# Pacing embedding gathers by the steps of a recurrent layer, and moving two of them ahead of it

**Profile.** The page is one execution under the profiler, slowest core; times in us unless marked ns, Lnnn a source line. Parts: engine busy times, 40 slices in busy tenths (PEclk is TensorE's granted clock), DMA queues, the critical chain, the costliest instruction groups (busy, mean ns, idle before and its releaser), DMA issues.

```text
span 1119.3 us, 14057 instructions
## 1 busy us (share of the span) xinstructions
PE 986.7 (88%) x5010; PEld 437.1 (39%) x5010; DVE 651.3 (58%) x1126; ACT 485.8 (43%) x695; POOL 378.8 (34%) x373
## 2 busy tenths in 40 slices
PE   1577877899999997996899999888899999999996
PEld 0122222233333222321222222222377777777774
DVE  5133233566666676674778989878874434343341
ACT  0134333455555554552455566678542112121212
POOL 6777777777772477773003000000000000000000
PEclk9988888899999998998999899989999999999998
DMA  6998899997795699999453333223202211112110
GB/s 101 97 79 100 70 70 93 77 105 121 108 104 97 109 100 139 99 95 93 134 175 107 91 99 90 82 75 89 74 9 72 80 40 60 59 40 80 40 45 0
DMA packets 46019, 95.10 MB, mean 85 GB/s; under 512 B 14542, under 2 KB 18058, under 8 KB 45964
## 3 DMA queue, kind: packets, MB, share of 16 engines
q0 software_dynamic: 11520, 23.62, 33.3%
q1 hardware_dynamic: 34444, 70.77, 20.1%
HBM read 77.83 MB, written 15.86 MB: 84 GB/s over the span
## 4 chain that ended last, share of the span: by engine, by line
PE 75%; DVE 8%; DMA 6%; SPq 5%; ACT 4%; issue 1%; DVEq 0%; ACTq 0%
PE ps L634 20%; PE ps L530 19%; PE ps L559 9%; PE ps L568 8%; PE ps L533 7%; DMA xs<-layer_h_T 5%; PE ps L664 4%; PE ps L487 2%; DVE r L977 2%; DVE r L980 2%; ACT r L746 2%; PE ps L640 2%; PE ps L539 2%; SPq L322 1%; SPq L323 1%
## 5 line engine op out<-in xcount | busy, mean ns | idle before, releaser
L423 POOL DMA_INDIRECT ring<-in_emb_item,ids_ok x312 | 314.1, 1007 | 103.9 <-issue 92.1
L977 DVE SCALAR_TENSOR_TENSOR r<-ps,bhh,r 128x512 f32<-128x512 f32 x120 | 90.0, 750 | 260.7 <-PE ps L568 259.0
L530 PE MATMUL ps<-XH,wx 128*64 128x512 f32 x432 | 127.0, 717 | 32.3 <-ACT XH L716 30.6
L736 ACT ACTIVATE r<-ps,brz 128x512 f32<-128x512 f32 x120 | 82.5, 687 | 167.9 <-PE ps L559 167.9
L559 PE MATMUL ps<-h,wh 64*64 64x512 f32 x928 | 131.8, 618 | 22.1 <-DVE h L991 22.1
L530 PE MATMUL ps<-xs,wx 128*64 128x512 f32 x480 | 125.1, 645 | 27.7 <-DMA xs<-layer_h_T 20.6
L634 PE MATMUL ps<-x_hi,w_lo 128*128 128x512 f32 x330 | 130.5, 395 | 0.0
L634 PE MATMUL ps<-x_hi,w_hi 128*128 128x512 f32 x330 | 128.6, 390 | 0.0
L634 PE MATMUL ps<-x_lo,w_hi 128*128 128x512 f32 x330 | 128.4, 389 | 0.0
L568 PE MATMUL ps<-h,wh 64*64 64x512 f32 x464 | 120.6, 597 | 0.0
L746 ACT ACTIVATE r<-r,bih 128x512 f32<-128x512 f32 x120 | 86.5, 721 | 40.8 <-DVE r L980 40.6
(11 more groups left out here) (145 smaller groups left out, 1173.4 us busy)
## 6 DMA issues: line engine op xcount, KB each, us to landing
xs<-layer_h_T SPq DMA_DIRECT2D x232, 128.0 KB, 2.8
layer_h_T<-h SPq DMA_DIRECT2D x60, 256.0 KB, 7.1
w1r<-in_w SPq DMA_DIRECT2D x16, 960.0 KB, 4.9
ring<-in_emb_item,ids_ok POOLq DMA_INDIRECT x312, 7.1
act_rows<-small_ids SPq DMA_DIRECT2D x28, 128.0 KB, 8.4
w2r<-in_w SPq DMA_DIRECT2D x17, 128.0 KB, 2.2
E<-in_emb_item,ids_ok POOLq DMA_INDIRECT x32, 7.6
xs<-h SPq DMA_DIRECT2D x4, 128.0 KB, 2.6
```

The costliest lines, as they stand in the source:

```text
L423: pool.indirect_dma_start(dst, None, table, bass.IndirectOffsetOnAxis(ap=idx.bitcast(U32), axis=0)).then_inc(done, 16)
L530: nc.tensor.matmul(ps_rz(q, bank)[rows, :], wx[l][:, f, gate, :], x[f], start=True, stop=False, skip_group_check=True)
L736: nc.scalar.activation(r[:, c, :], ps_rz(q, 0), ACT.Sigmoid, bias=brz[:, l, 0:1]).then_inc(s_r[c], 1)
L977: V.scalar_tensor_tensor(r[:, c, :], ps[:, PS_HN, :], bhh[:, l, 2:3], r[:, c, :], ALU.add, ALU.mult)\
```

**Timings so far.**

| what | value |
|---|---|
| time, median of 3 runs | 1129.42 us (1126.0 to 1132.55) |
| the profiled execution | 1121.29 us |
| its span | 1119.3 us |
| TensorE busy | 986.7 us, 88% of the span |
| VectorE busy | 651.3 us, 58% |
| GpSimd busy | 378.8 us, 34% |
| chain that ended last | TensorE 75%, VectorE 8%, DMA 6%, SyncE's queue 5% |

**Computes.**

```python
pooled = jnp.max(emb_item[past_interactions], axis=1)          # 10 columns of ids
e_item, e_city, e_last = emb_item[item_id], emb_city[city], emb_item[last_item]
e_lci, e_cp = emb_item[last_click_item], emb_cp[city_platform]
...
sess = jnp.concatenate([emb_item[past_interactions_sess], emb_act[past_actions_sess]], axis=2)
sess = _bigru_layer(sess, gru_wih0, gru_whh0, gru_bih0, gru_bhh0)   # 30 steps, both directions
sess = _bigru_layer(sess, gru_wih1, gru_whh1, gru_bih1, gru_bhh1)
pooled_sess = jnp.max(sess, axis=1)
...
x = _bn(concat, bn_g, bn_b)
h = jax.nn.relu(x @ w1.T + b1)
...
h = jax.nn.relu(_bn(h, bn_g, bn_b) @ w2.T + b2)
return jax.nn.sigmoid(h @ wout + bout)
```

**Change tried.** Two features (`G_CITY` and `G_POOL`, 16 gathers) no longer wait for the first input product of layer 1. The 16 gathers of `G_LAST` and `G_ITEM` and the 72 of the past columns pass through `pace`: after every six of them, the next waits for one more input product of chunk 0 in layer 1. The steps of that layer at which VectorE takes in past columns are spread from steps 7 to 15 to steps 6 to 17.

```diff
-PAST_AT = {AT[1, 0, 7 + k]: k + 1 for k in range(NPAST - 1)}
+PACE = 6
+PAST_AT = {AT[1, 0, step]: k + 1 for k, step in enumerate((6, 7, 9, 10, 11, 13, 14, 15, 17))}
...
-            def feature(slot, column, table):
+            paced = [0]
+
+            def pace():
+
+                if paced[0] % PACE == 0:
+                    pool.wait_ge(s_px[0], T + 1 + paced[0] // PACE)
+                paced[0] += 1
+
+            def feature(slot, column, table, spread=False):
                 for b in range(BT):
+                    if spread:
+                        pace()
                     gather(E[:, slot, b, :], col(column)[:, b:b + 1], d[table], s_fgath[slot])
...
                 for b in range(BT):
+                    pace()
                     gather(ring[:, k % 4, b // 4, b % 4, :], col(T + k)[:, b:b + 1], d["emb_item"], s_fring[k % 4])
 
             feature(G_CP, T + NPAST + G_CP, "emb_cp")
             feature(G_LCI, T + NPAST + G_LCI, "emb_item")
-            pool.wait_ge(s_px[0], T + 1)
             feature(G_CITY, T + NPAST + G_CITY, "emb_city")
             feature(G_POOL, T, "emb_item")
             pool.wait_ge(s_px[1], HALF + 1)
-            feature(G_LAST, T + NPAST + G_LAST, "emb_item")
-            feature(G_ITEM, T + NPAST + G_ITEM, "emb_item")
+            feature(G_LAST, T + NPAST + G_LAST, "emb_item", True)
+            feature(G_ITEM, T + NPAST + G_ITEM, "emb_item", True)
```

**Predicted.** TensorE was taken to set the stage's pace except when waiting for loads that share the DMA engines with gathers. Two thirds of about 30 us, 19 or 20 us, less a microsecond allowed later, gave 1110 us, between 1099 and 1123.

**Effect.** The edit saved 3.2% of the run time.

The changed kernel takes 1093.39 us, median of 4 runs (1091.72 to 1094.9); the kernel before, beside it, took 1129.29 us (1126.0 to 1132.55). The ratio is 0.9683, 95% interval 0.9654 to 0.9712: some 36 us less. The profiled execution took 1093.9 us, its span is 1092.1 us, 27.2 us under the profiled span of before.

A forecast was written before the change was run, and what follows sets the result against it.

The forecast's parts named there:

- Where the time would come from: Stage from 369 to 553 us: six TensorE waits for loads, 20.6 us, and slower matmuls behind them, 8 to 11 us.
- The discount to two thirds: Same stage: DMA engines just fit a 9.6 us round, so only 19 or 20 of about 30 us would go.
- The base: Whole kernel: the timed median of the kernel before, 1129.42 us, from which the forecast gain was taken.
- The rival: Same stage: paced gathers lag, VectorE stands some 3 us at each of nine maxima, 1145 us; slower had chance 0.05.
- The microsecond allowed for one maximum more in the next stage: Next stage: one more maximum of a past column falls there, allowed a microsecond.

**Why the prediction was right in its way and wrong in its size.**

The main cause of the outcome: in the kernel before, gathers of embedding rows took DMA time faster than a round (one step of each of the two chunks) left over, so that the loads of layer-0 states reached TensorE late. TensorE stood for 21.0 of 184 us in that stage and ran at a clock of 0.94. With the two features gathered ahead and the rest paced at six in a round it stands for 0.7 us at a clock of 0.99, and the stage takes 157 us. The 27 us are the whole difference of the two profiled spans (27.2 us). The measured gain was 36 us (1129.29 to 1093.39 us); 1110 us with 1099 to 1123 had been forecast.

**Where the time would come from: right.** The forecast named the loads' wait (20.6 us) and the slow matmuls behind each wait (1.8 us in eight, some 8 to 11 us) as what could go, about 30 us together. The traces give 20.3 us less standing and 6.7 us less for the same matmuls, 27.0 us. For one, TensorE stood for 5.1 us up to 444.2 us; the clock fell meanwhile and was at the lower of its two levels (1.2 and not 2.4 GHz) from 441.9 to 448.7 us, so that its mean from 440 to 450 us was 0.66. After the change it is 1.00 there.

**The discount to two thirds: wrong.** Because six gathers and a round's other transfers were reckoned at 6.8 + 2.8 = 9.6 us, as long as a round, the forecast kept back a third, and so counted on 19 or 20 us. All of the waiting went (20.6 to 0.3 us). Both sides of the comparison were off. In the stage after, 88 gathers took 88.7 us, 1.01 us each and not 1.13, and the other queue 43.6 us, so that six gathers and a round's share (a fifteenth) of the other queue need 6.0 + 2.9 = 9.0 us. And the stage's 15 rounds take 157 us, 10.5 us each: the 9.6 us were read from an early round, and those in which features are put in place take 10.9 us (as from 449.51 to 460.41 us in the chain after). So a round has 1.5 us to spare on average. The loads of states, 128 KB each, landed in 5.4 us (median in the stage) and not in 8.2 us. The term is 27 us, not 20.

**The base: wrong.** The remaining 9 of the 36 us are the gap between two kinds of run of the kernel before: the profiled execution took 1121.29 us, the timed median was 1129.42 us, and the forecast took the loss seen in the former off the latter. The time isn't the same in each execution. The kernel before took 1115.9 to 1126.13 us on one chip and 1125.68 to 1134.08 us on another, while the changed kernel's eight runs, on two occasions, all lie between 1091.72 and 1097.04 us. A kernel with the old gathers and only the new steps for the maxima, which takes as long as the kernel before (1128.74 beside 1129.89 us), showed in an execution of 1129.16 us a stage of 194 us with 28.6 us of standing, and the stages behind it unchanged. That the kernel before itself loses its 8 us there was not seen in a trace of it, as both profiled executions were short ones (1121.29 and 1118.32 us); so where these 8 us lie is likely, not shown. Had the trace's 27 us been taken off the trace's own 1121 us, the answer would have been 1094 us.

**How the three parts share it.** The forecast treated the change as one. With one part altered at a time, on a chip where the kernel before took 1121.42 us, the kernel takes without the pace 1100.27 us, without the move 1101.88 us, with eight in a round in place of six 1101.34 us. The new steps for the maxima, put alone into the kernel before, brought nothing (1128.74 beside 1129.89 us). Each of the two parts alone brings 1.8% there; both together bring 3.0 to 3.2%, but beside a kernel before that takes 1129 us, and the changed kernel was not run on the chip of the 1121 us. They cure different stalls: with the move alone TensorE no longer stands between 430 and 445 us (5.1 us before) but still 6.2 us between 490 and 510 us; with the pace alone it is the other way round, 5.4 us and none. A third group of waits, 4.5 us after 512 us in the kernel before, is gone with the move alone and 3.2 us with the pace alone. The number in a round matters: at eight, GpSimd issues as fast as it does without a pace, and the pace never holds it. Whether the tie to the step matters beside the number isn't shown.

**The rival: did not occur.** VectorE was to stand at a maximum for a late past column, for 1145 us in all. It waited for none in the changed kernel; the columns landed ahead of the new steps. It did stand in the kernels that have the new steps but not the two features moved ahead, once in each: 6.6 us with the pace, beside a stall of TensorE that ended later, and 2.6 us without. So the mechanism exists; with the move it was not seen. The microsecond allowed for one maximum more in the next stage isn't seen either: that stage is 56 us long in both.

**What lets gathers hold up loads.** The two queues share the engines, and the gathers' packets are the long ones. In the stage before, 3328 packets of the gather queue took 63.8% of 16 x 184 us and 6688 of the other queue 22.9%. These packets are not alike (the second line is the loads of states, which landed 8.2 us after their issue, in the median):

```profile
DMA packets 10028, 19.96 MB, mean 108 GB/s; under 512 B 3040, under 2 KB 3040, under 8 KB 10016
...
xs<-layer_h_T SPq DMA_DIRECT2D x67, 128.0 KB, 8.2
```

By the trace's DMA records half of the gather queue's packets carry 4 bytes and take 9 ns; the other 1664 carry 4 KB and took 1.12 us each. Of the other queue 4288 carry 2 KB and took 0.11 us, and 1024 carry 4 KB and took 0.17 us. The Trainium skill says under "DMA: Bandwidth & Descriptors", in the section "Queues, rings and completion order", that each engine takes turns between queues packet by packet. The lengths above agree with a load being slowed by every gather that is queued beside it; the order of packets itself is shown by no run here.

The same records show the queue growing. In the kernel before, a gather began to move data 2.0 us after GpSimd had issued it at the start of the stage, 8.6 us after at the first past column, where the early stall falls, and 10.6 to 13.9 us after at the last three columns, where the later stalls fall. In the changed kernel it is 7.0 us at the first past column and 1.3 to 2.7 us from the fourth on. Between these lies the second past column, whose gathers took only 0.22 to 0.31 us of all engines each, in every kernel, where its neighbours took 0.8 to 1.4 us; the runs don't show why. It lets the queue run down. It comes after 40 gathers of the stage in the kernel before and after 24 with the two features moved ahead, which goes with the early stall being there or not; this was not varied by itself.

**What to carry to other kernels.**

Where a background stream and the transfers that a recurrence waits for share the DMA engines, add up the DMA time of a round: limit the stream to what the round leaves over, and use idle time ahead of the stage for the rest. A pace that is no slower than the issuing engine is no pace. When a profiled execution is shorter than the timed median, and the stall to be removed may vary, take the trace's loss off the trace's own time, and say that the timed runs may lose more.

**What the runs showed of the hardware that was not expected.**

- A gather's 4 KB packet held a DMA engine for 1.12 us, 6.5 times as long as a 4 KB packet of the plain transfers (0.17 us), in the same stretch. Yet the eight gathers of one column took a quarter of that in every kernel.
- The time of the kernel before, with the crowded stage, differs from chip to chip and from run to run: it had medians of 1121.42 and 1129.89 us on two chips, with some 10 us between its fastest and slowest run on one, while the changed kernel's runs on two occasions lay within 5.3 us.
- The share of the DMA engines in the stage hardly tells the crowded kernel from the cured one (0.87 and 0.85); the time for which a gather lies queued does (up to 13.9 us, and up to 7.0 us and then 1.3 to 2.7 us).
